# Last bridge, choice of experts and sending of tokens in one stage; mask loads by key tile; first keys on SyncE

### Which function is being tuned?

```python
x = ln(x + attn0(x))                   # causal, relative bias
x = ln(x + xattn0(x, ctx, mask))       # 1601 keys, full 2048 x 1601 mask
x = ln(x + ffn0(x))                    # quantised
x = ln(x + attn1(x))                   # causal
x = ln(x + xattn1(x, ctx, padding))    # 1601 keys
x = ln(x + moe(x))

def moe(x):
    gates = softmax(x @ Wg)                          # 8 experts
    expert = argmax(gates)
    gate = gates at expert
    pos = number of earlier tokens with this expert
    keep = pos < 2048 // 8
    h = gelu(rows of each expert @ W1[e])            # 256 -> 1024
    return gate * keep * (h @ W2[e])                 # 1024 -> 256
```

### What does the change do?

The bridge `e1`, `route` and the sends of `experts` become one stage, `last_bridge`. It rates, chooses and ranks by blocks of four tiles, between the blocks of the bridge, with the counts of earlier blocks carried on, and GpSimd sends each block once its slots are known. SyncE loads the weights of experts 0 and 1 in this stage. The functions close, finish and turn in it are those of the bridge. In the causal attentions SWITCH goes from 4 to 6. In all four attentions the first head's keys are loaded by SyncE and no longer by ScalarE. The mask is loaded by single tiles, one after each of the heads 1 to 12, in place of three loads of four tiles after head 1, and ScalarE's program of that attention is written out in place of a loop.

```diff
-    SWITCH = 4 if causal else 8
+    SWITCH = 6 if causal else 8
...
-                    if known(h) > 0:
-                        side(sp, k_exp[b], k_dram, (1, 2, 2), head_in[b], h)
+                    side(sp, k_exp[b], k_dram, (1, 2, 2), head_in[b], h)
...
-                    if known(h) > 0:
-                        side(sp, k_max[b], k_dram, (1, 2, 2), max_in[b], h)
+                    side(sp, k_max[b], k_dram, (1, 2, 2), max_in[b], h)
...
-                def body_and_loads(act, h, pair, b):
-                    body(act, h, pair, b)
-                    if known(h, b) == 1:
-                        for to, what, sem in beside:
+                if beside:
+                    for h in range(H):
+                        body(act, h, h // 2, h % 2)
+                        for to, what, sem in beside[h - 1:h] if h >= 1 else ():
                             act.dma_start(to, what).then_inc(sem, 16)
-                side(act, k_max[0], k_dram, (1, 2, 2), max_in[0], 0)
-                side(act, k_exp[0], k_dram, (1, 2, 2), head_in[0], 0)
-                per_head(body_and_loads)(act)
+                else:
+                    per_head(body)(act)
...
+def last_bridge(nc, tag, x_tok, eye, fm, o_tok, w, wg, before, ones_sq, slot, back, gate_keep, rows_dram, sent, ready,
+                early):
...
+    NB = T // BANK
+    TB = NT // NB
+    YB, LB = 4, 2
+    order = [("close", 0), ("close", 1), ("finish", 0), ("close", 2), ("finish", 1), ("turn", 0), ("close", 3),
+             ("finish", 2), ("turn", 1), ("choose", 0), ("finish", 3), ("turn", 2), ("choose", 1), ("turn", 3),
+             ("choose", 2), ("choose", 3)]
...
+                def rate(g):
+                    pe.wait_ge(tp_kept, tp_use["turn", g, FT - 1] + 1)
+                    if g >= LB:
+                        pe.wait_ge(sent_to, g - LB + 1)
+                    for t in range(TB):
+                        for k in range(FT):
+                            last = pe.matmul(logits[g % LB][:, t, :], fm[:, k, g, t * P:(t + 1) * P], wg[:, k, :],
+                                             start=k == 0, stop=k == FT - 1)
+                    last.then_inc(made, 1)
+                def place(g):
+                    pe.wait_ge(chosen, g + 1)
+                    tiles = hot_bf[:, TB * g:TB * (g + 1), :]
+                    last = pe.matmul(ranks[g % LB][:, :, :].rearrange("p t e -> p (t e)"), before[:, :],
+                                     tiles.rearrange("p t e -> p (t e)"), start=True, stop=True, skip_group_check=True)
+                    for t in range(TB):
+                        for s in range(t):
+                            last = pe.matmul(ranks[g % LB][:, t, :], ones_sq[:, :], hot_bf[:, TB * g + s, :],
+                                             start=False, stop=True, skip_group_check=True)
+                        if g > 0:
+                            last = pe.matmul(ranks[g % LB][:, t, :], ones_sq[:, :], count_bf[:, g, :], start=False,
+                                             stop=True, skip_group_check=True)
+                    last.then_inc(ranked, 1)
+                for sem, value in ready:
+                    pe.wait_ge(sem, value)
+                for kind, g in order:
+                    if kind == "close":
+                        close(g)
+                    elif kind == "turn":
+                        turn(g)
+                    elif kind == "choose":
+                        rate(g)
+                        place(g)
...
+                act.wait_ge(spread_out, NB)
+                act.activation(ex[:, :, :], ex[:, :, :], ACT.Exp).then_inc(expd, 1)
...
+                def choose(g):
+                    at = slice(TB * g, TB * (g + 1))
+                    rated = logits[g % LB]
+                    dve.wait_ge(made, g + 1)
+                    then(dve.tensor_reduce(top[:, at], rated, op=ALU.max, axis=AX.X))
+                    dve.tensor_tensor(ex[:, at, :], rated, wide(top[:, at]), ALU.subtract).then_inc(spread_out, 1)
+                    then(dve.tensor_tensor(hot[:, at, :], rated, wide(top[:, at]), ALU.is_ge))
+                    then(dve.tensor_tensor(hot[:, at, :], hot[:, at, :], cand[:, at, :], ALU.mult))
+                    then(dve.tensor_reduce(pick[:, at], hot[:, at, :], op=ALU.max, axis=AX.X))
+                    then(dve.tensor_tensor(hot[:, at, :], cand[:, at, :], wide(pick[:, at]), ALU.is_equal))
+                    dve.tensor_copy(hot_bf[:, at, :], hot[:, at, :]).then_inc(chosen, 1)
+                    if g + 1 < NB:
+                        then(dve.tensor_reduce(block_count[:, :], hot[:, at, :].rearrange("p t e -> p e t"), op=ALU.add,
+                                               axis=AX.X))
+                        then(dve.tensor_tensor(count[:, :], count[:, :], block_count[:, :], ALU.add))
+                        then(dve.tensor_copy(count_bf[:, g + 1, :], count[:, :]))
+                    then(dve.tensor_scalar(away[:, at], pick[:, at], -float(CAP), float(E * CAP), ALU.mult, ALU.add))
+                    dve.wait_ge(ranked, g + 1)
+                    then(dve.tensor_tensor(run[:, at, :], ranks[g % LB], hot[:, at, :], ALU.mult))
+                    then(dve.tensor_reduce(rank[:, at], run[:, at, :], op=ALU.add, axis=AX.X))
+                    then(dve.tensor_scalar(keep[:, at], rank[:, at], float(CAP), None, ALU.is_lt))
+                    then(dve.tensor_tensor(row[:, at], away[:, at], rank[:, at], ALU.add))
+                    then(dve.tensor_tensor(row[:, at], row[:, at], keep[:, at], ALU.mult))
+                    dve.tensor_copy(back[:, at], row[:, at])
+                    then(dve.tensor_scalar(alt[:, at], keep[:, at], -1.0, 1.0, ALU.mult, ALU.add))
+                    then(dve.tensor_tensor(alt[:, at], alt[:, at], token[:, at], ALU.mult))
+                    then(dve.tensor_tensor(row[:, at], row[:, at], alt[:, at], ALU.add))
+                    dve.tensor_copy(slot[:, at], row[:, at]).then_inc(sent_to, 1)
...
+                dve.wait_ge(expd, 1)
+                then(dve.tensor_reduce(sums[:, :], ex[:, :, :], op=ALU.add, axis=AX.X))
+                then(dve.reciprocal(gate[:, :], sums[:, :]))
+                then(dve.tensor_tensor(gate_keep[:, :], gate[:, :], keep[:, :], ALU.mult))
...
+                    if t % TB == 0:
+                        pool.wait_ge(sent_to, t // TB + 1)
+                    pool.indirect_dma_start(out=rows_dram[:, :], out_offset=bass.IndirectOffsetOnAxis(
+                        ap=slot[:, t:t + 1], axis=0), in_=x_tok[:, t, :], in_offset=None).then_inc(sent, 16)
+            @block.sync
+            def _(sp):
+                for to, what, sem in early:
+                    sp.dma_start(to, what).then_inc(sem, 16)
+def experts(nc, tag, x_tok, back, gate_keep, w1, w2, w1s, w2s, w_in, rows_dram, sent, res_dram, addend, ident, out_rows):
...
-                for t in range(NT):
-                    pool.indirect_dma_start(out=rows_dram[:, :], out_offset=bass.IndirectOffsetOnAxis(
-                        ap=slot[:, t:t + 1], axis=0), in_=x_tok[:, t, :], in_offset=None).then_inc(sent, 16)
...
-                weights(0, 0)
-                weights(1, 1)
...
-                          scan=([(mask_of(t), mask_in[t // 4], 16) for t in range(12)], largest),
+                          scan=([(mask_of(t), mask_in[t // 4], 64) for t in range(12)], largest),
...
-                          beside=[(mask_sb[:, 4 * n:4 * n + 4, :], mask_rows[:, 4 * n:4 * n + 4, :], mask_in[n])
-                                  for n in range(3)], group=1,
+                          beside=[(mask_sb[:, t, :], mask_rows[:, t, :], mask_in[t // 4]) for t in range(12)],
...
-                bridge(nc, "e1", x_tok, eye, fm_spare, o_tok=o_tok, w=wo, ready=[(e1_in, 48)])
-                if done(4):
-                    return
-                route(nc, "e1r", fm_spare, wg, before, ones_sq, slot, back, gate_keep)
-            experts(nc, "e1x", x_tok, slot, back, gate_keep, a["L1_ffn_W1"].rearrange("e d n -> (e d) n"),
-                    a["L1_ffn_W2"].rearrange("e n d -> (e n) d"), rows_dram, res_dram, o_tok, eye,
-                    out[0].rearrange("(t p) d -> p t d", p=P))
+                q = Mem(nc, inner, "e1w")
+                w1s = [q.sb(f"w1_{b}", [P, FT, HE]) for b in range(2)]
+                w2s = [q.sb(f"w2_{b}", [P, HET, D]) for b in range(2)]
+                w_in, sent = [q.sem(f"in{b}") for b in range(2)], q.sem("sent")
+                w1, w2 = (a["L1_ffn_" + k].rearrange("e n d -> (e n) d") for k in ("W1", "W2"))
+                first = []
+                for b in range(2):
+                    first += [(w1s[b][:, :, :], in_major(w1[b * D:(b + 1) * D, :]), w_in[b]),
+                              (w2s[b][:, :, :], in_major(w2[b * HE:(b + 1) * HE, :]), w_in[b])]
+                last_bridge(nc, "e1", x_tok, eye, fm_spare, o_tok, wo, wg, before, ones_sq, slot, back, gate_keep,
```

(150 more changed lines are left out.)

11 lines of the change are left out of this document (2 added, 9 removed).

### What did one profiled run look like?

The page is one execution under the profiler, slowest core; times in us unless marked ns, Lnnn a source line. Parts: engine busy times, 40 slices in busy tenths (PEclk is TensorE's granted clock), DMA queues, the critical chain, the costliest instruction groups (busy, mean ns, idle before and its releaser), DMA issues. The chain is left out here.

```text
span 3109.5 us, 97407 instructions
## 1 busy us (share of the span) xinstructions
PE 2680.8 (86%) x39178; PEld 1504.6 (48%) x39178; DVE 2207.0 (71%) x4429; ACT 1925.6 (62%) x3633; POOL 237.1 (8%) x499
## 2 busy tenths in 40 slices
PE   6699999968999999849177999998589999998395
PEld 3367777642444444334053566665224444443384
DVE  3778888648999999254945899982589999992213
ACT  5266666652788887734742677775527878887112
POOL 2000000021000000000001100000220000000202
PEclk9699999996999999969687999999769999999598
DMA  3462222122121111100003322220221211110243
GB/s 112 98 191 61 77 64 65 63 89 47 39 52 43 39 39 44 50 1 0 0 26 87 103 64 64 64 54 1 79 73 43 53 39 39 39 48 2 86 141 125
DMA packets 120695, 186.56 MB, mean 60 GB/s; under 512 B 32469, under 2 KB 89846, under 8 KB 120330
## 3 DMA queue, kind: packets, MB, share of 16 engines
q1 hardware_dynamic: 113226, 158.83, 18.7%
q10 hardware_dynamic: 5568, 18.02, 2.0%
q0 software_dynamic: 1536, 4.20, 0.4%
HBM read 147.90 MB, written 32.24 MB: 58 GB/s over the span
## 5 line engine op out<-in xcount | busy, mean ns | idle before, releaser
L877 ACT ACTIVATE x0a_probs<-x0a_scores 128x512 f32<-128x512 f32 (+1 forms) x832 | 438.6, 599 | 153.0 <-PE x0a_scores L750 150.1
L877 ACT ACTIVATE x1a_probs<-x1a_scores 128x512 f32<-128x512 f32 (+1 forms) x832 | 438.5, 599 | 152.9 <-PE x1a_scores L750 149.9
L930 DVE TENSOR_REDUCE x0a_max_part<-x0a_ring 128x1 f32<-128x512 f32 x768 | 481.8, 684 | 41.3 <-PE x0a_ring L734 24.4
L930 DVE TENSOR_REDUCE x1a_max_part<-x1a_ring 128x1 f32<-128x512 f32 x768 | 481.6, 684 | 41.5 <-PE x1a_ring L734 24.7
L877 ACT ACTIVATE c_mask<-a0a_scores 128x512 f32<-128x512 f32 (+3 forms) x640 | 322.3, 535 | 190.7 <-PE a0a_scores L758 129.1
L877 ACT ACTIVATE a1a_probs<-a1a_scores 128x512 f32<-128x512 f32 (+3 forms) x640 | 311.4, 535 | 131.7 <-PE a1a_scores L763 77.9
L734 PE MATMUL x1a_ring<-x1a_k_max,x1a_q_max 97*32 97x512 bf16 (+1 forms) x4096 | 343.5, 350 | 29.9 <-DMA x1a_k_max<-x_key_row 29.3
L734 PE MATMUL x0a_ring<-x0a_k_max,x0a_q_max 96*32 96x512 bf16 (+1 forms) x4096 | 343.3, 351 | 19.4 <-DMA x0a_k_max<-kx_parts 18.9
L750 PE MATMUL a0a_scores<-a0a_q_exp,a0a_k_exp 99*32 99x512 bf16 (+3 forms) x2560 | 352.3, 351 | 5.9 <-DMA a0a_q_exp<-a0a_max_row 4.6
L734 PE MATMUL a0a_ring<-a0a_k_max,a0a_q_max 96*32 96x512 bf16 (+3 forms) x2560 | 321.1, 370 | 19.4 <-DMA a0a_band_m<-band_lines 16.1
L750 PE MATMUL x1a_scores<-x1a_q_exp,x1a_k_exp 100*32 100x512 bf16 (+1 forms) x3264 | 322.7, 382 | 9.2 <-DMA x1a_q_exp<-x1a_max_row 4.7
(11 more groups left out here) (360 smaller groups left out, 4052.4 us busy)
## 6 DMA issues: line engine op xcount, KB each, us to landing
e1x_w<-in_L_ffn_W_dram SPq DMA_DIRECT2D x16, 1024.0 KB, 8.2
c_mask<-in_mask_1x1xSxS_ff_dram ACTq DMA_DIRECT2D x4, 3202.0 KB, 22.5
q_parts<-a_parts SPq DMA_DIRECT2D x48, 128.0 KB, 1.8
k_parts<-a_parts SPq DMA_DIRECT2D x48, 128.0 KB, 1.8
a0a_q_max<-q_parts SPq DMA_DIRECT2D x16, 192.0 KB, 3.1
a0a_q_max<-q_parts SPq DMA_DIRECT2D x48, 64.0 KB, 2.9
a0a_q_exp<-q_parts SPq DMA_DIRECT2D x16, 192.0 KB
a0a_q_exp<-q_parts SPq DMA_DIRECT2D x48, 64.0 KB
```

What stands on the lines that cost most here:

```text
L877: act.activation(probs[(b * NG + g) % 2][kt - kts[0]][0:rows, lo:hi], scores[score_bank(n, b)][0:rows, lo - base:hi - base], ACT.Exp).then ...
L930: dve.tensor_reduce(max_part[:, at, c:c + 1], bank[:, 0:w], op=ALU.max, axis=AX.X).then_inc(emptied, 1)
```

### How long did it take before?

| what | value |
| --- | --- |
| median of 3 runs | 3118.04 us (3115.76 to 3118.65) |
| the profiled execution | 3111.27 us, span 3109.5 us |
| TensorE busy | 2680.8 us (86%) |
| VectorE busy | 2207.0 us (71%) |
| ScalarE busy | 1925.6 us (62%) |
| GpSimd busy | 237.1 us (8%) |
| mean granted TensorE clock | 0.911 |

### What was expected?

The prediction took the last 250 us to be bound by a chain (bridge, logit matmuls, VectorE's choice, 16 sends), not a busy engine. Sum: 3118 - 18 (last stage) - 4 (SWITCH) + 2 (first keys) = 3098 us, range 3085 to 3112.

### What happened to the run time?

Faster: a run takes 1.4% less time than it did.

The kernel takes 3074.31 us (median of 4 runs, 3072.39 to 3077.43), against 3116.9 us before (4 runs): 42.6 us less, a ratio of 0.9864 with a 95% interval of 0.9847 to 0.9881. The execution that was profiled took 3077.43 us (span 3075.6 us). The profiled execution of before took 3111.27 us, 5.6 us under that kernel's median, so the two traces differ by 34 us only.

A forecast was written before the change was run, and what follows sets the result against it.

The forecast's parts named there:

- the last stage: End of the kernel, bridge to experts: rating by blocks lets twelve sends lie under later blocks, four remain; 18 us saved.
- the mask by single tiles: Mask loads in the attention: worth nothing, since TensorE never waits for the mask.
- the first keys on SyncE: Start of all four attentions: four more issues ahead of the first matmul, no second queue competing; 2 us lost in all.
- the way to the last slots: Last stage: first block rated about 2893, each block 3.4 us rating and 3.5 us choosing, last slots ready about 2924.
- The 2 us taken off for hand-offs: Last stage: 18 us saved taken rather than the sum's 20, for hand-offs between engines.
- SWITCH from 4 to 6: Causal attentions: about seven units of head 1 move from the start into head 0, cheaper; 2 us each, 4 in all.
- The fear that each head would wait for its later maxima: Attention heads: maxima turned two key tiles later; if 30 heads each wait 1 us, about 3128 us; slower given 0.07.

### Why was the prediction too high?

The forecast was 3098 us, within 3085 to 3112, and the kernel took 3074.31 us: the direction was right, the size somewhat under half. The main cause of the measured outcome is the last stage. Put alone into the kernel before, it took 3090.94 us against 3115.3 us, 24.4 us less, of 42.6 us in all. Two steps of the prediction failed outright: the mask by single tiles, put at nothing, gave 9.0 us, and the first keys on SyncE, put down as a loss of 2 us, gave 7.5 us. Two terms were too small, the last stage and SWITCH.

- **Last stage, forecast 18 us, measured 24.4 us.** The mechanism was right: TensorE rates the first block of tokens after the second block's transposes, twelve of sixteen sends lie under later blocks, and four remain. With the last stage alone, but all sends held until all slots were known, the kernel took 3107.14 us against 3117.25 us, so that 15.9 us of the gain were given back. What was mis-sized is the way to the last slots. The forecast gave four blocks 31 us, from 2893 to 2924; its own terms, 6.9 us of rating and choice for each, make 27.6 us, and nothing is named for the other 3 us. In the trace of the whole change they took 26.1 us (2882.45 to 2908.55). The first block's rating took 1.85 us and not 3.4 us, as it followed straight on busy TensorE work: the granted clock was 1.00 there, the level of 2.4 GHz, and 0.50, that of 1.2 GHz, in the later blocks, which took 3.42 to 3.56 us each. And TensorE goes on to the next block while VectorE still works out slots. The 2 us taken off for hand-offs did come, but at the end of the chain: from the last send to the first transposes of the experts it took 6.3 us, where the prediction kept the 4.3 us of before. The hand-over of all engines to the experts' stage now stands behind the sends and no longer ahead of them: the experts' rows begin to be read back 2.4 us after the last send and not 1.5, and the other 1.1 us lie behind that issue.
- **Mask by single tiles, forecast nothing "since TensorE never waits for it", measured 9.0 us.** This is the clearest failure: a term was put at nothing because no instruction of TensorE waits for the mask. But three loads of 3.2 MB at once fill the DMA engines (share 0.90 and 1.02 between 190 and 230 us), and in that time TensorE stood still for 5.9 us, of which one gap of 3.66 us is put down to "issue", that is to nothing that the profile shows. The list of TensorE's waits had this gap, in a row of 4.1 us, and the prediction does not speak of it. With the mask by single tiles alone (3106.27 us against 3115.3 us) the gaps are gone and the first attention's heads take 469.1 us in place of 478.9. With only ScalarE's loop written out, and the three loads as they were, the kernel took 3113.93 us against 3117.25 us, not clear of no change, and the gap was there. So the three loads are shown to be the cause. That the gap is a wait for instructions, which also come by DMA, is inferred: a 16 KB packet of the instruction queue that seems to be TensorE's came late, inside the gap, and TensorE went on 1.5 us after the packet's end (226.90 after 225.39), as it did 1.3 to 1.6 us after it in the five other traces with these loads. By the Trainium skill, Runtime: NRT & Kernel Launch, section Instruction fetch mechanics, an engine's sequencer streams its program in 16 KiB blocks over a DMA queue of its own; the trace agrees in size, with 309 packets for 5.06 MB, 16.4 KB each. No run here delays such a block by itself.
- **First keys on SyncE, forecast a loss of 2 us, measured a gain of 7.5 us.** The prediction counted four more issues ahead of the first matmul, and they are there: with this part alone the last load that the first units need was issued 2.3 us later. But from its issue to the first matmul it then took 3.4 us, not 7.4 us, with no second queue beside it. The prediction had seen that no second queue competes, and took it for the smaller of the two effects; that weighing is the step that failed. The four waits of TensorE at the starts of the attentions fell by 6.4 us in the trace of that part alone (79.6 to 73.2), and the kernel took 3107.82 us against 3115.3 us. The Trainium skill, DMA: Bandwidth & Descriptors, section Issuing engines are not separate DMA queues, says that DMAs of different engines run on the same 16 DMA engines and interleave there. The trace agrees: between 76 and 96 us the 64 KB pieces of the queries took 6.8 us from issue to landing (median) beside ScalarE's loads, and 2.9 us with all loads on SyncE's queue.
- **SWITCH from 4 to 6, forecast a gain of 4 us, measured 7.4 us (about 4 to 10).** The step was right, matmuls moved out of the start and came back cheaper, and its size too small. With this part alone (3107.89 us against 3115.3 us) each prologue, the units of matmuls for the row maxima ahead of the first scores, got 3.8 us shorter, 33.2 us in place of 37.0 in the first attention. That attention's heads kept their length and the second causal attention's took 3.3 us more, so the traces show a gain of 3.6 us in one and 0.5 us in the other; that their sum meets the forecast of 2 us for each is luck. The rest of the 7.4 us is open. The fear that each head would wait for its later maxima did not come true: the only waits of this kind are those of each attention's first head, 4.3 us in the first one.
- **The whole.** The four parts alone give 24.4 + 9.0 + 7.5 + 7.4 = 48.3 us, the change 42.6 us. The traces place part of the difference in the first attention: prologue and heads together take 515.9 us before, 506.1 with the mask by single tiles alone, 512.3 with SWITCH alone, and 507.0 with the whole change, where the two gains added would give 502.5. Part of this shows in TensorE's waits: with the whole change it has two gaps of the "issue" kind among these heads, 1.2 us together, each beside or right behind the load of a single mask tile, and with the mask by single tiles alone it has none. The rest is open, and the timed runs leave some microseconds either way.

### What carries over to other kernels?

A large load that nobody waits for can still cost time: look at the stretches where the DMA share is near 1 and compare TensorE's busy time and instruction count there with the stretches beside them, and take idle time put down to "issue" in such a stretch seriously. Loads that open a stage did better here in one queue, in the order in which they are wanted, than on two queues where later needs run beside the first. Where a row of small sends follows a choice, count the sends that a choice by blocks lets lie under it: here 12 of 16 at 1.27 us each, 15.2 us, and holding them back cost 15.9 us. The blocks gave some 9 us more, as the choice too went on between the bridge's blocks.

### What had not been expected of the hardware

With the DMA engines full, small transfers took several times as long: between 190 and 235 us a load of 128 KB took 15.7 us to land and the rows of maxima 5.3 us, against 3.0 and 1.7 us with the mask by single tiles alone. These come from the DMA issues of that stretch, before and with the mask alone (KB each, median us to landing):

```profile
a0a_band_m<-band_lines SPq DMA_DIRECT2D x1, 128.0 KB, 15.7
a0a_q_exp<-a0a_max_row SPq DMA_DIRECT2D x3, 4.0 KB, 5.3
```

```profile
a0a_band_m<-band_lines SPq DMA_DIRECT2D x1, 128.0 KB, 3.0
a0a_q_exp<-a0a_max_row SPq DMA_DIRECT2D x3, 4.0 KB, 1.7
```

The price depends on what runs at the moment: in the whole change, with one load of a single tile in this stretch, the 128 KB took 8.9 us and the rows 1.7 us. Before, VectorE and ScalarE fell off too, from 15.80 and 13.27 us of the 20 from 170 to 190 us to 10.37 and 8.69 us of the 20 from 210 to 230 us. After the gap of 3.66 us TensorE ran at a granted clock of 0.50, the level of 1.2 GHz, from 226.9 to 230 us, where it had been 1.00 before the gap, so a standstill is paid for a second time after its end.
